# Transposes of the output phase through one PSUM bank, and the youngest chain's potentials in the bank set free

## The chip, the cores and the metric

The kernel runs on one core of a Trainium2 chip. The metric is the device time of one execution in microseconds (us); of the kernel before it was taken three times, and the median counts. The core has five engines that run beside each other, each with its own queue: TensorE (PE, with its weight loads as PEld), VectorE (DVE), ScalarE (ACT), GpSimd (POOL) and SyncE (SP), which issues most DMAs here.

## What is computed

The input is 128 sequences of 64 tokens with 1024 channels. A rank-16 adapter with its own index for each sequence, a causal sigmoid attention and a residual come first. Then a second adapter gives rise to 24 logits for each token; 16 of them are a 4 by 4 matrix that is normalised 50 times by row and by column (the Sinkhorn iterations), and the result mixes the four streams of 256 channels of a token, together with a branch product. All of it is float32.

```python
def step(carry, _):
    u, v = carry
    u = -jax.nn.logsumexp(Z + v[..., None, :], axis=-1)
    v = -jax.nn.logsumexp(Z + u[..., :, None], axis=-2)
    return ((u, v), None)
(u, v), _ = jax.lax.scan(step, (u0, v0), None, length=num_iters)   # 50
...
x_mixed = jnp.einsum('btij,btjc->btic', H_res, x_streams)
y_distributed = jnp.einsum('btc,btn->btnc', y, H_post)
return (x_mixed + y_distributed).reshape(B, T, nC)
```

## The kernel before, in words

Two sequences make a pair (128 rows), four pairs make a group, and there are 16 groups. A first phase (slots 0 to 15) works out, group by group, attention and logits. The output phase (slots 16 to 31; its groups are called groups 0 to 15 here) adds to the input, for each group, two kinds of products and stores the rows.

**The output phase.** A group has four pairs j and two halves of 512 channels. TensorE's `final(g, half)` (L614) works through a half in two quarters, k = 0 with the pairs 0 and 1, k = 1 with the pairs 2 and 3. A quarter is 16 recorded products of L632 (stationary tile `ut`, moving `t2`) and 8 of L640 (`obd`, `av`) into banks 4 to 7, one for each pair. `ut` is made by GpSimd (`spread_u2`, L1343, into one of two buffers `ubuf`), turned by TensorE (`turn_u`, L610, four recorded transposes for a pair j into bank j % 2) and copied out by ScalarE (`turned_u`, L883). VectorE's `add` (L1226) adds a pair's bank to the rows `xt` in place; there are eight adds to a group. SP stores the rows of two pairs (`store_c`, L382) after their last add, and only behind that loads `t2` and `xt` for the group after next (L361, L372).

**The order of the queues.** It is written out by hand. TensorE runs, for each group, `final(g, 0)`, two transposes of the next group, `final(g, 1)`, two transposes of the next group. VectorE and ScalarE divide each group into eight points k = 0 to 7 (`C_PTS`). At a point VectorE runs one add, k // 4 being its half and k % 4 its pair, and then the point's ticks; ScalarE runs the point's ticks and then, at the points 1, 2, 5 and 6, one copy `turned_u` of the next group. The second quarter of a group's first half needs the copies of the pairs 2 and 3, made at the points 5 and 6 of the group before it.

**The ticks.** The Sinkhorn iterations of all 8192 rows run as four chains c = 0 to 3, each of 106 ticks, 9.64 ticks to a slot (`RATE`), chain c from slot 4c + 4 on. A tick is a multiply on VectorE (`k_weigh`, L1067) of a matrix in SBUF by the potentials, a sum (`k_add`, L1074), on ScalarE a logarithm (`k_log`, L773) and an exponential (`k_recip`, L777) which writes the next potentials; the next multiply waits for it. In the output phase the groups 0 to 2 have three chains, 3 to 6 have two, 7 to 10 have chain 3 alone, and the rest have none. A chain has one tick at a point, sometimes two: for chain 3 alone the points with two are 2 and 7 in group 7, 4 in group 8, 1 and 6 in group 9, 2 and 7 in group 10. GpSimd's `spread_u2` for the groups 4, 8 and 12 waits for the end of the chains 1, 2 and 3 (`d_ok`, written by L1137 and L1181), which come at the end of the groups 2, 6 and 10.

**Where the potentials lie.** `uv_bank` gives a chain's bank for a slot; `None` stands for the chain's place in SBUF (`zone`). In the output phase chain 1 has bank 2, chain 2 has bank 3, and chain 3 has SBUF in the slots 16 to 19 (35 multiplies of L1067) and bank 2 from slot 20 on. Banks 0 and 1 are those of the transposes.

Of the kernel before, what the change touches and what calls it, by code (L numbers as in the profile page):

```python
# [27 lines left out]
ACT = mybir.ActivationFunctionType  # L28
# [5 lines left out]
P = 128  # L34
B, T, D = 128, 64, 1024
H, HD, R = 4, 256, 16
NA1, NA2 = 8, 64
NPAIR = B // 2
NGRP = NPAIR // 4
# [11 lines left out]
RATE = 9.64  # L51
A_PTS, C_PTS = 12, 8
PACKED = 8


BRANCH = [0] * 4 + [1] * 4 + [2] * 6 + [0] * 2
# [16 lines left out]
def uv_bank(slot, c):  # L73
    if slot < NGRP:
        return (1, 6, 7, None)[c]
    if c == 3 and slot < 20:
        return None
    return (None, 2, 3, 2)[c]


def uv_places():
# [21 lines left out]
def weighed(n):  # L103
    return n if n < HALF else n - 1


def program(nc, io):
    with ExitStack() as ctx:
        def sb(name, shape, dt=F32):
            return ctx.enter_context(nc.sbuf_tensor(name, shape, dt))  # L110
# [15 lines left out]
        ident = con[:, C_ID:C_ID + P]  # L126
# [64 lines left out]
        ps = ctx.enter_context(nc.psum_tensor("ps", [P, 8, 512], F32))  # L191
# [57 lines left out]
        u_ok = sem("u_ok", 2); ut_mm = sem("ut_mm", 2); ut_ok = sem("ut_ok", 2)  # L249
        f_mm = sem("f_mm", 4); f_ok = sem("f_ok", 4); out_ok = sem("out_ok", 4)  # L250
# [152 lines left out]
        def _(pe):  # L403
# [3 lines left out]
            for w in range(2):  # L407
                for k in range(2):
                    mm = pe.transpose(ps[:, 0, (2 * w + k) * H:(2 * w + k + 1) * H],
                                      bst[:, w, k * P:(k + 1) * P], ident[0:H, 0:H])  # L410
            mm.then_inc(bind_t, 1)
            for h in range(H):
                mm = pe.matmul(ps[:, 1 + h // 2, (h % 2) * HD:(h % 2 + 1) * HD],
                               ident[0:H, h:h + 1].broadcast_to([H, P]), bst[:, 1, :],
                               start=True, stop=True)
            mm.then_inc(vrow, 1)
            pe.wait_ge(a1_scaled, 2)
            for h in range(H):
                for k in range(2):
                    c = (2 * h + k) * P  # L420
                    mm = pe.matmul(ps[:, 3, h * P:(h + 1) * P], a1qk[:, c:c + P], a1c[:, c:c + P],
                                   start=(k == 0), stop=(k == 1))
# [96 lines left out]
            def score(g):  # L519
# [5 lines left out]
                if g == 1:  # L525
                    pe.wait_ge(tc_ev, 16)
                for j in (0, 2, 1, 3) if g >= PACKED else range(4):
                    if g >= PACKED and j == 1:
                        pe.wait_ge(s_mm[u], 4 * body + 2)
# [70 lines left out]
                logit(b)  # L600


            def turn_u(g, k):
                for j in (2 * k, 2 * k + 1):
                    pe.wait_ge(u_ok[j % 2], 2 * g + k + 1)
                    if g or k:

                        pe.wait_ge(ut_ok[j % 2], 2 * g + k)
                    for h in range(H):
                        mm = pe.transpose(ps[:, j % 2, h * P:(h + 1) * P],  # L610
                                          ubuf[:, j % 2, h * P:(h + 1) * P], ident)
                    mm.then_inc(ut_mm[j % 2], 1)

            def final(g, half):  # L614
                u, body = g % 2, g // 2
                if half == 0:
                    pe.wait_ge(t2_in[u], 128 * (body + 1))
                    pe.wait_ge(av_in[u], 16 * (body + 1))
                    pe.wait_ge(ob_ok[u], body + 1)
                for k in range(2):  # L620
                    if half == 0:
                        pe.wait_ge(ut_ok[0], 2 * g + k + 1)
                        pe.wait_ge(ut_ok[1], 2 * g + k + 1)
                    for j in (2 * k, 2 * k + 1):
                        if g or half:

                            pe.wait_ge(f_ok[j], 2 * g + half)
                        for h in range(2):
                            n = 2 * half + h
                            for q in range(2):  # L630

                                pe.matmul(ps[64 * q:64 * q + 64, 4 + j, h * HD:(h + 1) * HD],  # L632
                                          ut[:, u, j, n * P + 64 * q:n * P + 64 * q + 64],
                                          t2[:, u, 2 * j + q, :], start=(h == 0), stop=False,
                                          skip_group_check=True)
                    for h in range(2):
                        n = 2 * half + h
                        for j in (2 * k, 2 * k + 1):
                            rows = slice(32 * j, 32 * j + 32)
                            mm = pe.matmul(ps[:, 4 + j, h * HD:(h + 1) * HD],  # L640
                                           obd[rows, u, n * P:(n + 1) * P],
                                           av[rows, u, n * HD:(n + 1) * HD], start=False,
                                           stop=True, skip_group_check=True)
                            if h == 1:
                                mm.then_inc(f_mm[j], 1)

            for u in range(2):
                pe.wait_ge(q_ok[u], NBODY)
# [3 lines left out]
            def last_weighed():  # L652
                for c, bank in BORROWED:
                    pe.wait_ge(k_w[c], weighed(last_in(c, bank) + 1))
            for k in range(2):
                turn_u(0, k)
            last_weighed()
            for g in range(NGRP):
                for half in range(2):
                    final(g, half)  # L660
                    if g + 1 < NGRP:
                        turn_u(g + 1, half)


        @block.scalar
        def _(act):
# [68 lines left out]
            def magnitude(g, k):  # L735
                u, body = g % 2, g // 2
                act.wait_ge(s_mm[u], 4 * body + (4 if g >= PACKED else 2 * k + 2))
                act.activation(soft[:, u, 2 * k:2 * k + 2, :], scores_of(g, k),
# [136 lines left out]
            def turned_u(g, j):  # L875
                u, b = g % 2, j % 2
                act.wait_ge(ut_mm[b], 2 * g + j // 2 + 1)
                if g >= 2:

                    act.wait_ge(f_mm[j], 2 * g - 2)  # L880
                if g == 0 and j == 0:
                    act.wait_ge(tw_mm, 16)
                act.activation(ut[:, u, j, :], ps[:, b, :], ACT.Copy).then_inc(ut_ok[b], 1)  # L883

            for j in range(4):
                turned_u(0, j)
            for g in range(NGRP):
                for k in range(C_PTS):
                    ticks(NGRP + g, k, C_PTS)
                    if k in (1, 2, 5, 6) and g + 1 < NGRP:  # L890
                        turned_u(g + 1, (1, 2, 5, 6).index(k))


        @block.vector
# [532 lines left out]
```

## Time and profile before

| | us |
|---|---|
| time, median of three runs | 753.52 |
| the three runs | 753.46, 753.52, 754.29 |
| time of the profiled execution | 760.06 |
| its span (first to last instruction) | 758.3 |

| engine | busy, share of the span |
|---|---|
| PE | 534.6 us, 71% |
| PEld | 372.3 us, 49% |
| DVE | 484.4 us, 64% |
| ACT | 326.7 us, 43% |
| POOL | 200.9 us, 26% |

The time of the profiled execution is longer than the median by 6.5 us. All rows come from that execution and count microseconds from the start of its span. A share of the whole span says little here, because the phases have different limits; the output phase lies between 457 and 753 us. In the rows, PEclk is the granted clock of TensorE as a share of full speed: 1.00 is 2.4 GHz and 0.5 is 1.2 GHz. A name such as `zone<-zone,ps` says what is written and what is read; `ps` is PSUM, all other names here are SBUF. In the rows of windows a number in brackets with an x counts instructions, and the last three numbers are PEclk, the busy share of the DMA engines and GB/s. What stands in square brackets at the end of a row is the idle time of the engine before it and what ended it.

### The profile page before, as it was taken

The numbers are of one execution on the slowest core, as the hardware profiler recorded it, in microseconds if no ns is written. First come the engines' busy times: TensorE is split into PE (matmuls) and PEld (weight loads), VectorE is DVE, ScalarE is ACT, GpSimd is POOL, SyncE is SP. The second block draws the span as 40 slices with busy tenths as digits, with TensorE's granted clock in tenths as the row PEclk, the third lists the DMA queues.
The fourth block names the chain that finished last, engine by engine and source line by source line (L and its number), as shares of the span: only waits on it lengthen the run. The fifth ranks groups of instructions, "written<-read, shape, count | busy, mean of one in ns | idle before, by whom it ended". The sixth has DMA issues, their size and how long they took to land.

```text
span 758.3 us, 15023 instructions
## 1 busy us (share of the span) xinstructions
PE 534.6 (71%) x5260; PEld 372.3 (49%) x5260; DVE 484.4 (64%) x1218; ACT 326.7 (43%) x1120; POOL 200.9 (26%) x212
## 2 busy tenths in 40 slices
PE   4386578777885576675464257668678679989996
PEld 3375457655654454454443134334344346656653
DVE  5101223565656856858779867999998998984342
ACT  0023144445544645645647553555445444441110
POOL 0110264223333213303021053122232224444430
PEclk9688567866666875665756559667889788999999
DMA  7987527855651534533426301546768689999997
GB/s 281 363 317 243 187 60 239 284 190 193 208 166 38 172 116 150 183 120 128 128 93 232 121 29 56 203 175 223 267 206 298 241 285 323 376 370 405 408 401 288
DMA packets 92046, 166.19 MB, mean 219 GB/s; under 512 B 12405, under 2 KB 62338, under 8 KB 90882
## 3 DMA queue, kind: packets, MB, share of 16 engines
q1 hardware_dynamic: 86850, 146.70, 55.4%
q0 software_dynamic: 3840, 9.77, 4.0%
q10 hardware_dynamic: 1280, 8.75, 2.9%
q8 instruction: 42, 0.69, 0.4%
q14 instruction: 34, 0.28, 0.1%
HBM read 124.62 MB, written 44.76 MB: 223 GB/s over the span
## 4 chain that ended last, share of the span: by engine, by line
issue 30%; DVE 27%; PE 16%; POOL 9%; ACT 6%; DMA 6%; SPq 5%; DVEq 0%; POOLq 0%; ACTq 0%
DVE zone L1067 11%; DVE zone L1074 7%; DVE xt L1226 6%; PE ps L632 5%; DMA cbuf<-tab_t 3%; PE ps L640 3%; ACT zone L773 2%; ACT ps L777 2%; PE ps L437 2%; POOL mbd L1253 2%; POOL m_g L1244 2%; POOL lg_g L1244 2%; POOL c_g L1244 2%; SPq L361 1%; SPq L300 1%
## 5 line engine op out<-in xcount | busy, mean ns | idle before, releaser
L773 ACT ACTIVATE zone<-zone 128x64 f32<-128x64 f32 x396 | 98.8, 250 | 188.0 <-DVE zone L1074 187.5
L632 PE MATMUL ps<-cbuf 128*64 128x256 f32 x1024 | 144.9, 428 | 49.5 <-ACT cbuf L883 21.2
L1067 DVE TENSOR_TENSOR zone<-zone,ps 128x256 f32<-128x256 f32 x353 | 139.7, 416 | 58.5 <-ACT ps L777 57.2
L1074 DVE TENSOR_REDUCE zone<-zone 128x64 f32<-128x256 f32 x388 | 148.4, 413 | 4.0
L632 PEld LDWEIGHTS ps<-cbuf 128*64 128x64 f32 x1024 | 75.7, 151 | 105.2 <-issue 52.6
L1226 DVE TENSOR_TENSOR xt<-xt,ps 128x512 f32<-128x512 f32 x128 | 85.2, 679 | 51.4 <-PE ps L640 44.0
L1343 POOL TENSOR_TENSOR ubuf<-d_all,u_all 128x512 f32<-128x512 f32 x64 | 66.6, 1065 | 111.9 <-PE ps L610 90.5
L1284 POOL TENSOR_TENSOR prob<-prob,con 128x512 f32<-128x512 f32 x16 | 20.4, 1274 | 285.2 <-ACT prob L757 285.2
L498 PE MATMUL ps<-xt,bt 128*32 128x128 f32 x2048 | 84.7, 342 | 15.4 <-issue 15.4
L498 PEld LDWEIGHTS ps<-xt,bt 128*32 128x32 f32 x2048 | 77.6, 156 | 23.0 <-issue 20.2
L777 ACT ACTIVATE ps<-zone 128x64 f32<-128x64 f32 x357 | 81.2, 228 | 11.2
L640 PE MATMUL ps<-av,obd 32*128 32x256 f32 x512 | 78.0, 425 | 0.0
L640 PEld LDWEIGHTS ps<-av,obd 32*128 32x128 f32 x512 | 46.8, 197 | 31.9 <-issue 27.9
L883 ACT ACTIVATE cbuf<-ps 128x512 f32<-128x512 f32 x64 | 36.5, 585 | 51.2 <-PE ps L610 51.2
L997 DVE SCALAR_TENSOR_TENSOR prob<-ps,soft 128x512 f32<-128x512 f32 x32 | 21.9, 688 | 44.1 <-ACT soft L751 43.9
L545 PE MATMUL ps<-prob,bn 128*32 128x256 f32 x128 | 16.0, 585 | 43.0 <-issue 22.2
L508 PE MATMUL ps<-con,btc 128*128 128x128 f32 x16 | 6.5, 407 | 51.9 <-DVE xb L986 51.9
L477 PE MATMUL ps<-ubuf,cbuf 128*128 128x256 f32 x128 | 41.9, 484 | 0.0
L610 PE MATMUL ps<-con,ubuf 128*128 128x128 f32 x256 | 39.6, 303 | 2.2 <-POOL ubuf L1343 2.2
L1330 POOL TENSOR_TENSOR obd<-o_all,con 128x512 f32<-128x512 f32 x16 | 16.6, 1039 | 82.7 <-PE ps L640 74.9
L610 PEld LDWEIGHTS ps<-con,ubuf 128*128 128x128 f32 x256 | 30.7, 153 | 14.4 <-issue 13.2
L555 PEld LDWEIGHTS ps<-cbd,obd 128*128 128x128 f32 x128 | 26.1, 302 | 16.8 <-DVE obd L1013 9.0
(128 smaller groups left out, 636.3 us busy)
## 6 DMA issues: line engine op xcount, KB each, us to landing
xt<-in_x SPq DMA_DIRECT2D x32, 1024.0 KB, 7.4
xt<-in_xrow SPq DMA_DIRECT2D x32, 1024.0 KB, 8.0
out<-xt SPq DMA_DIRECT2D x32, 1024.0 KB, 6.6
bt<-in_bx SPq DMA_DIRECT2D x256, 64.0 KB
cbuf<-tab_t SPq DMA_DIRECT2D x128, 128.0 KB, 3.8
zone<-in_b2g ACTq DMA_DIRECT2D x2, 2048.0 KB, 10.2
cbuf<-in_a2c ACTq DMA_DIRECT2D x4, 1024.0 KB, 10.6
tab_t<-av SPq DMA_DIRECT2D x8, 512.0 KB
```

Of the source, the lines that this page charges most:

```text
L477: mm = pe.matmul(ps[:, 3, (j - j0) * HD:(j - j0 + 1) * HD], a2_tab[:, c * D + g * P:c * D + (g + 1) * P], wbr[:, k * HD:(k + 1) * HD], sta ...
L498: mm = pe.matmul(ps[32 * j:32 * j + 32, 0, w * P:(w + 1) * P], bt[:, u, w, 32 * j:32 * j + 32, c], xt[:, u, j, c * P:(c + 1) * P], start=( ...
L610: mm = pe.transpose(ps[:, j % 2, h * P:(h + 1) * P], ubuf[:, j % 2, h * P:(h + 1) * P], ident)
L632: pe.matmul(ps[64 * q:64 * q + 64, 4 + j, h * HD:(h + 1) * HD], ut[:, u, j, n * P + 64 * q:n * P + 64 * q + 64], t2[:, u, 2 * j + q, :], s ...
L640: mm = pe.matmul(ps[:, 4 + j, h * HD:(h + 1) * HD], obd[rows, u, n * P:(n + 1) * P], av[rows, u, n * HD:(n + 1) * HD], start=False, stop=T ...
L773: act.activation((lrow if row else lcol)[c], small[c], ACT.Ln).then_inc(k_ln[c], 1)
L777: act.activation(uv_at(c, n), (lrow if row else lcol)[c], ACT.Exp, scale=-1.0).then_inc(k_uv[c], 1)
L1067: dve.tensor_tensor(t4(c), (kr if row else kc)[c] .rearrange("p (t i j) -> p t i j", i=4, j=4), bc(uv_at(c, n - 1).rearrange("p (t j) -> p ...
L1074: dve.tensor_reduce(s4(c), t4(c), AX, ALU.add).then_inc(k_sum[c], 1)
L1226: dve.tensor_tensor(v, v, ps[:, 4 + j, :], ALU.add).then_inc(f_ok[j], 1)
L1244: pool.indirect_dma_start(dst[:, g % 2, :], None, tab, bass.IndirectOffsetOnAxis(idx[:, g, k:k + 1], 0)).then_inc(done[g % 2], 16)
L1343: pool.tensor_tensor(ubuf[:, b, :].rearrange("p (k r j) -> p k r j", r=R, j=H), bc(d_all[:, pair, :].rearrange("p (k j) -> p k j", j=H), 2 ...
```

## The change

`turn_u` turns one pair instead of two, always into bank 0, and waits for the copy of the transpose before it. `final` does one quarter instead of two. TensorE's order becomes quarter, transpose, quarter, transpose, and so on. ScalarE makes its four copies at the points 1, 3, 5 and 6 instead of 1, 2, 5 and 6, all out of bank 0. Chain 3 has its potentials in bank 1 in all slots of the output phase. Nothing is changed in the two buffers `ubuf`, in GpSimd's, VectorE's and SP's order, or in the number of instructions.

```diff
+TURNED = (1, 3, 5, 6)
...
 def uv_bank(slot, c):
     if slot < NGRP:
         return (1, 6, 7, None)[c]
-    if c == 3 and slot < 20:
-        return None
-    return (None, 2, 3, 2)[c]
+    return (None, 2, 3, 1)[c]
...
-            def turn_u(g, k):
-                for j in (2 * k, 2 * k + 1):
-                    pe.wait_ge(u_ok[j % 2], 2 * g + k + 1)
-                    if g or k:
-                        pe.wait_ge(ut_ok[j % 2], 2 * g + k)
-                    for h in range(H):
-                        mm = pe.transpose(ps[:, j % 2, h * P:(h + 1) * P],
-                                          ubuf[:, j % 2, h * P:(h + 1) * P], ident)
-                    mm.then_inc(ut_mm[j % 2], 1)
+            def turn_u(g, j):
+                b = j % 2
+                pe.wait_ge(u_ok[b], 2 * g + j // 2 + 1)
+                if g or j:
+                    pe.wait_ge(ut_ok[1 - b], 2 * g + (j + 1) // 2)
+                for h in range(H):
+                    mm = pe.transpose(ps[:, 0, h * P:(h + 1) * P],
+                                      ubuf[:, b, h * P:(h + 1) * P], ident)
+                mm.then_inc(ut_mm[b], 1)
...
-            def final(g, half):
+            def final(g, half, k):
...
-            for k in range(2):
-                turn_u(0, k)
+            for j in range(4):
+                turn_u(0, j)
             last_weighed()
             for g in range(NGRP):
                 for half in range(2):
-                    final(g, half)
-                    if g + 1 < NGRP:
-                        turn_u(g + 1, half)
+                    for k in range(2):
+                        final(g, half, k)
+                        if g + 1 < NGRP:
+                            turn_u(g + 1, 2 * half + k)
...
-                act.activation(ut[:, u, j, :], ps[:, b, :], ACT.Copy).then_inc(ut_ok[b], 1)
+                act.activation(ut[:, u, j, :], ps[:, 0, :], ACT.Copy).then_inc(ut_ok[b], 1)
...
-                    if k in (1, 2, 5, 6) and g + 1 < NGRP:
-                        turned_u(g + 1, (1, 2, 5, 6).index(k))
+                    if k in TURNED and g + 1 < NGRP:
+                        turned_u(g + 1, TURNED.index(k))
```

## Rows read from the trace of the kernel before

**Rows 1.** Windows by group, 3 to 10: length, busy PE, PEld, DVE, ACT, POOL, PEclk, DMA

```profile
536.60:561.30 24.70, 17.48 (x112) 10.32 (x112) 22.91 (x52) 10.86 (x44) 8.40 (x8) 0.84 0.70 235
561.30:580.60 19.30, 15.71 (x112) 9.34 (x112) 18.00 (x47) 10.63 (x44) 6.15 (x6) 0.91 0.80 282
580.60:604.20 23.60, 17.80 (x112) 10.38 (x112) 21.09 (x47) 11.39 (x45) 6.16 (x6) 0.82 0.73 260
604.20:624.10 19.90, 16.02 (x112) 9.75 (x112) 18.16 (x48) 10.20 (x41) 4.09 (x4) 0.84 0.85 285
624.10:639.50 15.40, 14.81 (x102) 9.35 (x104) 13.51 (x32) 6.53 (x23) 6.36 (x7) 0.82 0.89 316
639.50:654.30 14.80, 14.80 (x122) 9.30 (x120) 13.04 (x28) 6.85 (x25) 7.14 (x8) 1.00 1.02 355
654.30:668.90 14.60, 14.18 (x118) 8.95 (x114) 13.09 (x30) 6.92 (x25) 6.74 (x7) 1.00 0.99 350
668.90:683.40 14.50, 12.85 (x106) 8.10 (x104) 12.49 (x28) 6.38 (x21) 4.37 (x5) 1.00 1.03 398
```

**Rows 2.** Groups of instructions by form from 420 us on: multiplies of SBUF alone

```profile
L1067 DVE TENSOR_TENSOR zone<-zone 128x256 f32<-128x256 f32 x35 | 21.0, 600 | 3.9 <-ACT zone L777 3.9
```

**Rows 3.** Line L1067 from 456 to 562 us: shortest, median, longest in ns

```profile
L1067 DVE TENSOR_TENSOR zone<-zone,ps x60: 358/414/423, 458.6 to 561.2; 128x256 f32<-128x256 f32 x60
L1067 DVE TENSOR_TENSOR zone<-zone x34: 409/419/2977, 470.8 to 561.5; 128x256 f32<-128x256 f32 x34
```

**Rows 4.** Timeline around the longest multiply: start, duration, engine, line

```profile
553.15 0.97 POOL L1335 DMA_INDIRECT av<-tab_av,idx  x1
...
553.53 2.98 DVE L1067 TENSOR_TENSOR zone<-zone 128x256 f32<-128x256 f32 x1
...
554.14 2.07 POOL L1343 TENSOR_TENSOR ubuf<-d_all,u_all 128x512 f32<-128x512 f32 x2
```

**Rows 5.** Timeline of DVE in group 8: four adds

```profile
643.18 0.68 DVE L1226 TENSOR_TENSOR xt<-xt,ps 128x512 f32<-128x512 f32 x1
...
644.64 0.68 DVE L1226 TENSOR_TENSOR xt<-xt,ps 128x512 f32<-128x512 f32 x1
...
646.09 0.68 DVE L1226 TENSOR_TENSOR xt<-xt,ps 128x512 f32<-128x512 f32 x1
...
647.89 0.69 DVE L1226 TENSOR_TENSOR xt<-xt,ps 128x512 f32<-128x512 f32 x1 [0.25 <-PE ps L640]
```

**Rows 6.** Timeline of ACT: a copy before group 7, one in group 8

```profile
624.01 0.58 ACT L883 ACTIVATE cbuf<-ps 128x512 f32<-128x512 f32 x1
...
645.20 0.58 ACT L883 ACTIVATE cbuf<-ps 128x512 f32<-128x512 f32 x1
```

**Rows 7.** Timeline of PE: a quarter after a wait, two transposes and a quarter

```profile
624.69 3.68 PE L632 MATMUL ps<-cbuf 128*64 128x256 f32 x16 [3.88 <-ACT cbuf L883]
628.30 1.79 PE L640 MATMUL ps<-av,obd 32*128 32x256 f32 x8
...
643.82 1.09 PE L610 MATMUL ps<-con,ubuf 128*128 128x128 f32 x8
644.85 1.95 PE L632 MATMUL ps<-cbuf 128*64 128x256 f32 x16
646.72 1.13 PE L640 MATMUL ps<-av,obd 32*128 32x256 f32 x8
```

**Rows 8.** Timeline of POOL: first `ubuf` of the groups 4, 8 and 12

```profile
539.50 2.25 POOL L1343 TENSOR_TENSOR ubuf<-d_all,u_all 128x512 f32<-128x512 f32 x2 [10.64 <-DVE d_all L1181]
...
626.33 2.06 POOL L1343 TENSOR_TENSOR ubuf<-d_all,u_all 128x512 f32<-128x512 f32 x2 [7.20 <-DVE d_all L1181]
...
685.10 2.06 POOL L1343 TENSOR_TENSOR ubuf<-d_all,u_all 128x512 f32<-128x512 f32 x2 [3.29 <-DVE d_all L1181]
```

**Rows 9.** Timeline of DVE: the third add of the groups 7 and 11

```profile
630.12 0.69 DVE L1226 TENSOR_TENSOR xt<-xt,ps 128x512 f32<-128x512 f32 x1 [1.03 <-PE ps L640]
...
688.55 1.28 DVE L1226 TENSOR_TENSOR xt<-xt,ps 128x512 f32<-128x512 f32 x2 [2.33 <-DMA xt<-in_xrow]
```

More of the change, by code:

```diff
@@ L600, in _ @@
                 logit(b)
-            def turn_u(g, k):
-                for j in (2 * k, 2 * k + 1):
-                    pe.wait_ge(u_ok[j % 2], 2 * g + k + 1)
-                    if g or k:
-                        pe.wait_ge(ut_ok[j % 2], 2 * g + k)
-                    for h in range(H):
-                        mm = pe.transpose(ps[:, j % 2, h * P:(h + 1) * P],
-                                          ubuf[:, j % 2, h * P:(h + 1) * P], ident)
-                    mm.then_inc(ut_mm[j % 2], 1)
-            def final(g, half):
+            def turn_u(g, j):
[8 more added lines that the diff above has]
+            def final(g, half, k):
                 u, body = g % 2, g // 2
-                if half == 0:
+                if half == 0 and k == 0:
                     pe.wait_ge(t2_in[u], 128 * (body + 1))
@@ L619, in final @@
                     pe.wait_ge(ob_ok[u], body + 1)
-                for k in range(2):
[L621 to L635, printed above, removed]
+                if half == 0:
+                    pe.wait_ge(ut_ok[0], 2 * g + k + 1)
+                    pe.wait_ge(ut_ok[1], 2 * g + k + 1)
@@ L636, in final @@
+                for j in (2 * k, 2 * k + 1):
+                    if g or half:
+                        pe.wait_ge(f_ok[j], 2 * g + half)
                     for h in range(2):
                         n = 2 * half + h
[L638 to L645, printed above, removed]
+                        for q in range(2):
+                            pe.matmul(ps[64 * q:64 * q + 64, 4 + j, h * HD:(h + 1) * HD],
+                                      ut[:, u, j, n * P + 64 * q:n * P + 64 * q + 64],
+                                      t2[:, u, 2 * j + q, :], start=(h == 0), stop=False,
+                                      skip_group_check=True)
@@ new lines, in final @@
+                for h in range(2):
+                    n = 2 * half + h
+                    for j in (2 * k, 2 * k + 1):
+                        rows = slice(32 * j, 32 * j + 32)
+                        mm = pe.matmul(ps[:, 4 + j, h * HD:(h + 1) * HD],
+                                       obd[rows, u, n * P:(n + 1) * P],
+                                       av[rows, u, n * HD:(n + 1) * HD], start=False,
+                                       stop=True, skip_group_check=True)
+                        if h == 1:
+                            mm.then_inc(f_mm[j], 1)
@@ L654, in last_weighed @@
                     pe.wait_ge(k_w[c], weighed(last_in(c, bank) + 1))
-            for k in range(2):
-                turn_u(0, k)
+            for j in range(4):
+                turn_u(0, j)
             last_weighed()
```

## The prediction

> **What bounds the kernel now.** I read the output phase by groups first, since only it is changed. In groups 3 to 6, as in 0 to 2 ahead of them, VectorE is busy for 89 to 93% of each group and the granted clock of TensorE lies between its two levels, so TensorE waits there: VectorE's queue of adds and ticks sets the pace [rows 1]. In groups 7 to 10, with one chain left, two engines are close to the limit at once: VectorE has 13.04 of 14.80 us busy in group 8 and TensorE 14.80 of 14.80 at full clock [rows 1]. From group 11 on no ticks are left, and loads, quarters and stores follow each other.
>
> The second view is the multiplies of L1067. Those of chain 3 in the slots 16 to 19 read SBUF alone: 35 of them take 21.0 us, a mean of 600 ns [rows 2]. But their median is 419 ns, the same as the 414 ns of those that read the potentials from PSUM; only their longest is 2977 ns, where with PSUM it is 423 ns over 60 of them [rows 3]. The longest one lies beside GpSimd at work, from its gather at 553.15 to the end of two fills of `ubuf` at 556.21; it begins at 553.53 and ends at 556.51 [rows 4]. So a multiply of two SBUF operands stands still while GpSimd works, and one with an operand in PSUM does not.
>
> **The potentials in bank 1.** 35 multiplies at 0.419 us would be 14.7 us in place of 21.0 [rows 2, 3]: 6.3 us less, on the engine that sets the pace of groups 0 to 3. I take all of it, since VectorE's next work is queued behind each one. Bounds: 0 if ScalarE or a product is late next, 6.3 if nothing is. From slot 20 on the chain only changes banks: nothing.
> The Trainium skill (Perfetto Trace Analysis, Optimizing Scalar/DVE Operations) speaks against this half: an operand in PSUM costs VectorE about 125 ns of access against 60 in SBUF. As an estimate that would be 35 times 65 ns, 2.3 us back of the gain, and the sum would end 2.3 us later. By the trace's medians there is no such difference, so the sum has none.
>
> **The transposes one by one.** Count and duration stay. What is new is the wait: transpose j stands in TensorE's queue ahead of a quarter and now waits for ScalarE's copy of transpose j - 1, which ScalarE makes only behind the ticks of point 1, 3, 5 or 6. Queued behind the waiting transpose is the quarter that feeds VectorE's adds two points on: behind the copy at point 1 the quarter for add 4, at point 3 for add 6, at point 5 for the next group's add 0. Before, each transpose had the other bank, and these quarters waited for adds alone.
>
> One such loop at full clock, from the end of a point on VectorE: the copy begins 0.56 us later (644.64 to 645.20) and takes 0.58 [rows 5, 6]; TensorE starts 0.10 us behind a copy (624.01 and 0.58, to 624.69) [rows 6, 7]; four transposes are half of the eight that run from 643.82 to 644.85, 0.51; the quarter runs from 644.85 to 647.86, 3.01 [rows 7]; the add follows at 647.89, 0.03 [rows 5, 7]. Sum 4.79, say 4.8 us.
>
> With one chain a point with one tick takes 1.46 us (643.18 to 644.64 to 646.09) [rows 5], two points 2.92. The loop is 1.9 us longer, so the add is late and VectorE stands. Not every loop is paid: while VectorE waits for add 4, ScalarE has already made the copy of point 3, so the second loop is hidden by the first. A group costs the longer of two paths: A, points 0 and 1, loop, points 4 and 5, loop; or B, points 0 to 3, loop, points 6 and 7. With 1.46 us more for each point with two ticks:
> - Group 7 (two ticks at 2 and 7): A 2.92 + 4.8 + 2.92 + 4.8 = 15.4; B 7.30 + 4.8 + 4.38 = 16.5.
> - Group 8 (at 4): A 2.92 + 4.8 + 4.38 + 4.8 = 16.9; B 13.6.
> - Group 9 (at 1 and 6): A 4.38 + 4.8 + 2.92 + 4.8 = 16.9; B 16.5.
> - Group 10, as 7: 16.5.
>
> Together 66.8 us against 15.4 + 14.8 + 14.6 + 14.5 = 59.3 [rows 1]: **+7.5**. Bounds: 0 if the copies come before they are needed, and 4 times 3 loops of 1.9, +22, if none hides another.
>
> With two chains (groups 3 to 6) two points take on average 5.5, 4.8, 5.9 and 5.0 us, a quarter of each group's length, with the 2.6 us by which the multiply at 553.53 was blocked taken out of group 3 [rows 1, 4]; at full clock the loop fits. At the low level it doesn't: the quarter after a wait at 624.69 took 5.4 us in place of 3.0 [rows 7], which makes a loop of 7.2, and PEclk of 0.82 to 0.91 says that part of this stage runs so [rows 1]. I take 4.2 us, the middle, for a quarter after a wait, so a loop of 6.0; that is 0.5, 1.2, 0.1 and 1.0 us over two points, once in a group: **+2.8** over the four. Bounds 0 and, at 7.2 twice a group, about +15. With three chains two points are longer still: 0.
>
> **Transposes that come earlier in the queue.** The first transpose for a group now stands ahead of the quarter for add 2 of the group before it; it was behind. For groups 4, 8 and 12 its `ubuf` is only begun at 539.50, 626.33 and 685.10, when a chain has ended [rows 8]. Half of the 2.06 us of two fills is 1.03. For group 8: 626.33 + 1.03, 0.1, a transpose of 0.5 to 1.0 and a quarter of 3.0 to 5.4 end at 631.0 to 633.9, where add 2 ran at 630.12 [rows 8, 9]: +0.9 to 3.8, I take +2. For group 12: 685.10 + 1.03 + 0.1 + 0.51 + 3.01 = 689.75 against 688.55: +1.2. For group 4 I take +0.3. Together **+3.5**, bounds 2 and 6.
>
> GpSimd's fills go on two buffers as before and lie beside a quarter, at 1.03 us against 3.01 [rows 7, 8]: nothing, and up to 1 us a group where they are late. SP's loads and stores move with the last adds. In the groups without ticks a copy takes 0.58 us beside a quarter of 3.01 [rows 6, 7], so the waits there are hidden; one transpose more (0.51) stands between a group's load and its last add, twice on the way to the end, and loads that arrive less crowded give some of it back: **+0.5**, bounds -1 and +1.5.
>
> **Sum.** -6.3 + 7.5 + 2.8 + 3.5 + 0.5 = +8.0; I take +7.5, since the gate of group 8 and the first loop of group 7 overlap. Against the profiled execution of 760.06 that is 767.6; the median lies 6.5 us under that execution, and the same change makes it 753.5 + 7.5 = **761.0 us**.
>
> **Rivals.**
> - **Faster: TensorE has its transposes out in time.** If a loop costs no more than two points, only the blocked multiplies and the gate of group 12 count: 753.5 - 6.3 + 1.2 = 748.4. For it: in groups 3 to 6 the loop at full clock fits. Against it: in group 8 TensorE had no idle time at all [rows 1], and 4.8 is over 2.92. It decides in groups 7 to 10, from a loop under some 3 us on.
> - **Slower still: the clock.** More and shorter waits keep TensorE at the low level for longer; one quarter of each group 3 to 10 at 5.4 in place of 3.0 is 8 times 2.4, +19; half of it is hidden at two chains, so 761 + 12 = 773. For it: PEclk under 1 wherever TensorE waits; against it: 1.00 in groups 8 to 10 with small gaps [rows 1].
>   The Trainium skill (TensorE: Matmul & The Clock Gate, A second HAM failure mode: psum-queue depth-cycling) has such a case: idle moments between groups of matmuls as the PSUM banks go round made the clock oscillate. By that rule this rival is what happens; group 8 to 10 at 1.00 do not bear it out so far.
> - **Nothing to measure.** Loops that cost as much as the multiplies give back: about 753.5.
> - **The change doesn't do what it says for VectorE.** If a multiply with one operand in SBUF stood still as well, the 6.3 us would stay: 761 + 6.3 = 767. Against it: 423 ns at most over 60 [rows 3].
>
> **How the numbers follow.** Forecast 0.60, faster rival 0.17, clock 0.12, nothing 0.07, the last 0.04. A measurement of this kernel tells 0.2%, 1.5 us, from no change. So slower 0.60 + 0.12 + 0.04 = 0.76, same 0.07, faster 0.17. The range leaves out the far end of the faster rival and of the clock: 750 to 771. Its low end is the sum with the loops at one chain at a half and those at two chains and the gates of groups 4 and 8 at nothing, 753.5 - 6.3 + 3.7 + 1.2, some 752, and reaches into the faster rival; its high end is the sum with the gates at 6 and the two-chain loops at 10.
>
> **What would show it.** The multiplies of L1067 in slots 16 to 19 at 420 ns at most, and groups 0 to 3 shorter by 6 us together. VectorE idle ahead of L1226, waiting for L640, in groups 7 to 10, where it hardly was; TensorE's L610 waiting for ScalarE's L883; groups 7 to 10 at 16.5 to 17. L610 waiting for L1343 in groups 3, 7 and 11. I am wrong if groups 7 to 10 stay at 14.5 to 15, or if groups 0 to 3 don't get shorter.

## The result and the profile after

The changed kernel takes 778.9 us (median of four runs, 776.42 to 785.56) against 753.9 (753.46 to 755.43) measured beside it: a ratio of 1.034, with a 95% interval of 1.027 to 1.041. The direction was forecast, the size was not: +25 us where +7.5 was predicted, and outside the range of 750 to 771. Executions of this kernel fall into a fast and a slow state, and all ratios are of the fast ones alone, while medians are of all. The profiled execution took 777.27 us with a span of 775.5, so between the two profiled executions lie 17.2 us; the one of before lay 6.2 us over the median of 753.9, the one of after 1.6 under its own.

The windows by stage show where the time went. First the kernel before, then the changed one; the stretches are groups 0 to 3, 4 to 6, 7 to 10, 11, and 12 to 15, with the columns of [rows 1]. The first stretch begins with the first add, and every group ends with the end of its last add.

```profile
457.40:561.30 103.90, 72.73 (x448) 42.20 (x448) 96.98 (x239) 51.55 (x209) 25.06 (x24) 0.79 0.52 183
561.30:624.10 62.80, 49.53 (x336) 29.47 (x336) 57.25 (x140) 32.22 (x127) 16.40 (x16) 0.85 0.79 275
624.10:683.40 59.30, 56.65 (x438) 35.70 (x440) 52.14 (x114) 26.69 (x91) 24.62 (x24) 0.95 0.98 354
683.40:696.00 12.60, 12.37 (x102) 7.64 (x98) 6.61 (x12) 1.75 (x4) 5.17 (x5) 1.00 1.04 404
696.00:752.90 56.90, 53.44 (x432) 32.98 (x432) 20.56 (x33) 6.94 (x13) 17.43 (x17) 1.00 0.98 380
```

```profile
454.50:555.10 100.60, 69.27 (x426) 40.34 (x428) 90.53 (x239) 50.85 (x208) 23.93 (x24) 0.78 0.53 188
555.10:623.60 68.50, 52.88 (x338) 30.66 (x338) 55.05 (x141) 32.17 (x127) 17.52 (x17) 0.82 0.73 255
623.60:698.70 75.10, 64.67 (x464) 38.47 (x460) 52.21 (x114) 26.81 (x91) 24.73 (x24) 0.91 0.83 292
698.70:715.20 16.50, 14.89 (x106) 8.80 (x106) 6.70 (x13) 2.40 (x4) 5.23 (x7) 0.90 1.01 374
715.20:769.80 54.60, 53.33 (x428) 32.29 (x424) 20.51 (x32) 7.20 (x12) 17.37 (x17) 1.00 0.96 359
```

Groups 0 to 3 are 3.3 us shorter, groups 4 to 6 longer by 5.7, groups 7 to 10 by 15.8, group 11 by 3.9, the last four shorter by 2.3: together +19.8, the stretch from the first add to the last going from 295.5 to 315.3 us. In groups 7 to 10 VectorE does the same work (52.1 and 52.2 us) in 16 us more. TensorE shows 8 us more busy time, at a granted clock of 0.91 in place of 0.95; part of that is only that 464 of its products fall into this window and not 438.

Ahead of the first add there is one cost more, which the windows leave out. The four transposes of group 0 now wait for each other's copies. Two of the four are shown, before (one row) and in the changed kernel, where the other two have the second one's wait of 0.78 us:

```profile
448.93 2.03 PE L610 MATMUL ps<-con,ubuf 128*128 128x128 f32 x8 [1.97 <-POOL ubuf L1343]
```

```profile
443.29 1.09 PE L609 MATMUL ps<-con,ubuf 128*128 128x128 f32 x4 [1.97 <-POOL ubuf L1342]
445.16 1.09 PE L609 MATMUL ps<-con,ubuf 128*128 128x128 f32 x4 [0.78 <-ACT cbuf L882]
```

From the first transpose to the first add it is 8.5 us before (448.93 to 457.43) and 11.2 in the changed kernel (443.29 to 454.53): +2.7. With the 0.3 us by which the end behind the last add is longer the change costs 22.8 us in the profile. Only 17.2 show between the two spans, because the first phase, the same program in both, happened to end 5.6 us earlier in the profiled execution of the changed kernel.

The line of the multiplies in the changed kernel (shortest, median, longest in ns, groups 0 to 3) answers to [rows 3]: all 94 read PSUM, and none is longer than 422 ns.

```profile
L1066 DVE TENSOR_TENSOR zone<-zone,ps x94: 362/414/422, 455.7 to 555.4; 128x256 f32<-128x256 f32 x94
```

The waits of the changed kernel from 623 to 699 us (total, times, longest) name the loop: VectorE's adds (L1225) wait for the quarters (L638), and the transposes (L609) wait for ScalarE's copies (L882). The middle line is their weight loads, for which the profile names no cause.

```profile
DVE xt L1225 <- PE ps L638: 18.1, 9, 3.5
PEld ps L609 <- issue: 15.7, 15, 2.5
PE ps L609 <- ACT cbuf L882: 10.4, 8, 2.1
```

One turn of the loop, in group 7, on three engines: the copy of point 3 on ScalarE, what TensorE does with it, and the add for it on VectorE.

```profile
636.54 0.58 ACT L882 ACTIVATE cbuf<-ps 128x512 f32<-128x512 f32 x1
```

```profile
637.27 0.92 PE L609 MATMUL ps<-con,ubuf 128*128 128x128 f32 x4 [1.41 <-ACT cbuf L882]
638.11 3.29 PE L630 MATMUL ps<-cbuf 128*64 128x256 f32 x16
641.33 1.13 PE L638 MATMUL ps<-av,obd 32*128 32x256 f32 x8
```

```profile
635.98 0.68 DVE L1225 TENSOR_TENSOR xt<-xt,ps 128x512 f32<-128x512 f32 x1
...
642.50 0.69 DVE L1225 TENSOR_TENSOR xt<-xt,ps 128x512 f32<-128x512 f32 x1 [3.53 <-PE ps L638]
```

From the end of the point on VectorE (635.98) the copy begins 0.56 us later and TensorE starts 0.15 us behind its end, nearly as predicted. But TensorE had been idle for 1.41 us, and transpose and quarter take 5.2 us, from 637.27 to 642.46; the prediction had 0.51 and 3.01. The loop is 6.5 us instead of 4.8, and VectorE, with two points of work to lay into it, stands for 3.53.

Not every such wait brings the low level. In group 9 a transpose came after 2.10 idle us, and it and the first part of its quarter ran as at full clock:

```profile
672.41 0.63 PE L609 MATMUL ps<-con,ubuf 128*128 128x128 f32 x4 [2.10 <-ACT cbuf L882]
672.97 1.95 PE L630 MATMUL ps<-cbuf 128*64 128x256 f32 x16
```

### The profile page after: what moved, and what is told of

Read it like the earlier page. It is cut to its first block, busy times and chain, and to the rows that moved or that the text cites. A ratio compares the mean times of both kernels' runs of the same rounds, so it can differ in the third digit from the quotient of the medians.

```text
span 775.5 us, 15024 instructions
## 1 busy us (share of the span) xinstructions
PE 534.1 (69%) x5260; PEld 366.0 (47%) x5260; DVE 476.3 (61%) x1218; ACT 326.7 (42%) x1120; POOL 201.7 (26%) x212
## 4 chain that ended last, share of the span: by engine, by line
issue 29%; PE 29%; DVE 20%; POOL 9%; ACT 8%; SPq 3%; DMA 3%; DVEq 0%; POOLq 0%; ACTq 0%
PE ps L630 12%; DVE zone L1066 7%; PE ps L638 6%; DVE zone L1073 5%; DVE xt L1225 4%; PE ps L609 4%; ACT zone L772 3%; ACT ps L776 2%; PE ps L436 2%; POOL mbd L1252 2%; POOL m_g L1243 2%; POOL c_g L1243 2%; ACT cbuf L882 2%; POOL lg_g L1243 1%; SPq L299 1%
## 5 line engine op out<-in xcount | busy, mean ns | idle before, releaser
L1066 DVE TENSOR_TENSOR zone<-zone,ps 128x256 f32<-128x256 f32 x388 | 151.6, 415 | 62.4 <-ACT ps L776 61.3
L630 PE MATMUL ps<-cbuf 128*64 128x256 f32 x1024 | 150.7, 446 | 0.0
L1225 DVE TENSOR_TENSOR xt<-xt,ps 128x512 f32<-128x512 f32 x128 | 85.4, 680 | 82.9 <-PE ps L638 82.8
L630 PEld LDWEIGHTS ps<-cbuf 128*64 128x64 f32 x1024 | 78.4, 158 | 53.0 <-issue 32.3
L776 ACT ACTIVATE ps<-zone 128x64 f32<-128x64 f32 x392 | 89.2, 228 | 12.3
L609 PE MATMUL ps<-con,ubuf 128*128 128x128 f32 x256 | 49.1, 323 | 63.3 <-ACT cbuf L882 57.0
L497 PE MATMUL ps<-xt,bt 128*32 128x128 f32 x2048 | 78.1, 323 | 15.0 <-issue 14.9
L497 PEld LDWEIGHTS ps<-xt,bt 128*32 128x32 f32 x2048 | 71.7, 152 | 21.7 <-issue 19.6
L638 PE MATMUL ps<-av,obd 32*128 32x256 f32 x512 | 75.2, 412 | 0.0
L609 PEld LDWEIGHTS ps<-con,ubuf 128*128 128x128 f32 x256 | 31.9, 160 | 86.2 <-issue 78.6
L882 ACT ACTIVATE cbuf<-ps 128x512 f32<-128x512 f32 x64 | 37.5, 586 | 56.2 <-PE ps L609 56.2
L638 PEld LDWEIGHTS ps<-av,obd 32*128 32x128 f32 x512 | 45.6, 193 | 32.1 <-issue 28.5
```

The source lines that it names most:

```text
L497: mm = pe.matmul(ps[32 * j:32 * j + 32, 0, w * P:(w + 1) * P], bt[:, u, w, 32 * j:32 * j + 32, c], xt[:, u, j, c * P:(c + 1) * P], start=( ...
L609: mm = pe.transpose(ps[:, 0, h * P:(h + 1) * P], ubuf[:, b, h * P:(h + 1) * P], ident)
L638: mm = pe.matmul(ps[:, 4 + j, h * HD:(h + 1) * HD], obd[rows, u, n * P:(n + 1) * P], av[rows, u, n * HD:(n + 1) * HD], start=False, stop=T ...
L776: act.activation(uv_at(c, n), (lrow if row else lcol)[c], ACT.Exp, scale=-1.0).then_inc(k_uv[c], 1)
L882: act.activation(ut[:, u, j, :], ps[:, 0, :], ACT.Copy).then_inc(ut_ok[b], 1)
L1066: dve.tensor_tensor(t4(c), (kr if row else kc)[c] .rearrange("p (t i j) -> p t i j", i=4, j=4), bc(uv_at(c, n - 1).rearrange("p (t j) -> p ...
```

## The experiments

Time comparisons of this kernel are wide. Executions of the kernel before, run beside the experiments, lie between 748 and 764 us, and in the profiled ones the first transpose of the output phase begins between 438.9 and 449.7 us although the first phase is the same program everywhere. So the lengths of the stages in the profile are read first, each kernel's from one execution, and the times beside them. The stages vary too: where a stage is the same program in several kernels, its length differs by up to 1.7 us in groups 0 to 3 and up to 2.7 us in groups 4 to 6 between the kernels of the table. The table has the stages in us; "start" is the time from the first transpose to the first add, which "first to last add" doesn't contain.

| kernel | start | groups 0-3 | 4-6 | 7-10 | 11 | 12-15 | first to last add | ratio to before (95%) |
|---|---|---|---|---|---|---|---|---|
| before | 8.5 | 103.9 | 62.8 | 59.3 | 12.6 | 56.9 | 295.5 | 1 |
| changed | 11.2 | 100.6 | 68.5 | 75.1 | 16.5 | 54.6 | 315.3 | 1.034 (1.027 to 1.041) |
| one bank, potentials as before | 11.3 | 103.4 | 68.3 | 80.3 | 16.3 | 54.8 | 323.2 | 1.031 (1.020 to 1.042) |
| new order, two banks | 7.1 | 104.7 | 61.3 | 61.5 | 14.8 | 55.1 | 297.4 | 1.002 (0.997 to 1.006) |
| chain 2 in SBUF too | 7.4 | 108.4 | 66.4 | 58.4 | 12.5 | 57.8 | 303.4 | 1.003 (0.997 to 1.009) |
| early copies | 11.9 | 99.1 | 60.5 | 63.2 | 14.8 | 56.3 | 294.0 | 1.003 (0.999 to 1.008) |
| early copies, potentials as before | 11.9 | 104.9 | 60.5 | 63.1 | 16.4 | 54.7 | 299.6 | 1.010 (1.005 to 1.014) |
| waits of 7-10 filled | 11.4 | 102.3 | 65.8 | 70.0 | 14.8 | 56.8 | 309.7 | 1.025 (1.014 to 1.036) |
| waits of 4-10 filled | 11.2 | 100.6 | 65.2 | 70.0 | 14.8 | 55.9 | 306.5 | 1.029 (1.022 to 1.037) |
| two banks from group 4 | 11.4 | 101.2 | 63.0 | 61.8 | 14.8 | 54.7 | 295.5 | 1.009 (1.005 to 1.013) |
| pairs from group 4 | 11.6 | 101.0 | 60.8 | 58.6 | 12.7 | 58.3 | 291.4 | 0.996 (0.991 to 1.000) |
| that, and early copies to group 3 | 11.4 | 99.6 | 63.1 | 58.0 | 12.5 | 57.3 | 290.5 | 1.000 (0.996 to 1.004) |

Below, "output phase" is the column from the first to the last add.

**The two halves of the change.** Only the bank for the potentials taken back:

```diff
-    return (None, 2, 3, 1)[c]
+    if c == 3 and slot < 20:
+        return None
+    return (None, 2, 3, 2)[c]
```

> The transposes go one by one through bank 0 as in the change, but chain 3 keeps its potentials in SBUF in slots 16 to 19 and in bank 2 after, as in the kernel before. Theory (the wait for the copy is the loss, the bank for the potentials a gain of about 6 us): slower than the changed kernel by 4 to 7 us, some 30 us over the kernel before, with multiplies of L1066 up to 3 us long again. Rival (the potentials in bank 1 are themselves a loss, or no gain): as the changed kernel or faster than it.

The loss is all there: 784.1 us, 1.031. By its times it can't be told from the changed kernel, so the expected 4 to 7 us more are not shown. Its groups 0 to 3 are 2.8 us longer, with multiplies of SBUF operands up to 1572 ns; the rest of its longer phase is in group 9, where its clock was lower (0.75 in place of 0.95). The half that loses is the one bank for the transposes; what the other half is worth, this run leaves open.

**The order with two banks.** Transposes back in the banks 0 and 1 in turn, each waiting for the copy before last, the rest of the new order as it is, and the potentials as before:

```diff
-                if g or j:
-                    pe.wait_ge(ut_ok[1 - b], 2 * g + (j + 1) // 2)
+                if g or j >= 2:
+                    pe.wait_ge(ut_ok[b], 2 * g + j // 2)
...
-                    mm = pe.transpose(ps[:, 0, h * P:(h + 1) * P],
+                    mm = pe.transpose(ps[:, b, h * P:(h + 1) * P],
...
-                act.activation(ut[:, u, j, :], ps[:, 0, :], ACT.Copy).then_inc(ut_ok[b], 1)
+                act.activation(ut[:, u, j, :], ps[:, b, :], ACT.Copy).then_inc(ut_ok[b], 1)
```

> The new order (quarter, transpose, quarter, transpose; copies at points 1, 3, 5, 6), but the transposes have the banks 0 and 1 in turn and chain 3 its places of before. Theory (the loss is the wait for the copy of the transpose just before): within 4 us of the kernel before, since each transpose waits only for the copy of the transpose before last. Rival (the loss is the order: transposes stand ahead of quarters, wait for GpSimd, and break the runs of quarters): 15 us or more over the kernel before.

1.002 (0.997 to 1.006): the loss is gone, so the wait for the copy just before was it, and not the order. The waits of this run from 615 to 677 us have no wait of a transpose for a copy among the longest; one of a transpose is left, for GpSimd's first fill for group 8:

```profile
PEld ps L611 <- POOL ubuf L1344: 7.6, 3, 6.9
...
PE ps L611 <- POOL ubuf L1344: 6.5, 1, 6.5
```

Of groups 7 to 10 it stretches group 7 alone, to 18.6 us, and holds up add 2 there by 4.3. Group 11, with the same wait for group 12, is 2.2 us longer than before.

**The later copy by itself.** The kernel before with its second copy at point 3:

```diff
-                    if k in (1, 2, 5, 6) and g + 1 < NGRP:
-                        turned_u(g + 1, (1, 2, 5, 6).index(k))
+                    if k in (1, 3, 5, 6) and g + 1 < NGRP:
+                        turned_u(g + 1, (1, 3, 5, 6).index(k))
```

> The kernel before, with ScalarE's second copy at point 3 in place of 2 and nothing else changed. Theory: no change within 2 us, since with two banks the transposes have time until then. Rival (the later copy is itself the loss): 8 us or more over the kernel before.

0.994 (0.988 to 1.000): no loss. With two banks this copy can come a point later at no cost.

**Copies one point earlier.** The changed kernel, with one number list changed:

```diff
-TURNED = (1, 3, 5, 6)
+TURNED = (0, 2, 4, 6)
```

> The changed kernel with ScalarE's copies at the points 0, 2, 4 and 6 in place of 1, 3, 5 and 6, so that three points instead of two lie between a copy and the add that its loop feeds. Theory (the loop from copy to add is longer than the points it has): groups 7 to 10 take 62 to 68 us in place of 75.1, groups 3 to 6 lose their waits, 10 to 15 us under the changed kernel. Rival (one bank costs by itself, whenever it is copied): within 4 us of the changed kernel.

The output phase takes 294.0 us, groups 7 to 10 take 63.2, groups 4 to 6 lose nothing; the time is 759.41 us, 1.003. In the groups one bank is not dear by itself; ahead of the first add it still is, with 11.9 us against 8.5. What is dear in the groups is a loop of copy, transpose, quarter and add that has two points to fit in where it needs three.

**The clock inside the waits.** The changed kernel with work for TensorE laid into the waits of groups 7 to 10, six transposes of the identity into bank 2, which chain 1 has left and nobody reads there:

```diff
                 b = j % 2
+                if 8 <= g <= 11 and j:
+                    for _ in range(6):
+                        pe.transpose(ps[:, 2, 0:P], ident, ident)
                 pe.wait_ge(u_ok[b], 2 * g + j // 2 + 1)
```

> The changed kernel with six transposes of the identity into bank 2, which nobody reads, ahead of each waiting transpose j = 1, 2, 3 of groups 8 to 11 (turned during groups 7 to 10): about 1 us of TensorE work laid into the wait. Theory (half of the loss in these groups is the low clock behind each wait): granted clock 1.00 over groups 8 to 10, all quarters there at about 3.0 us, groups 7 to 10 in 66 to 69 us in place of 75.1. Rival (the loop alone, at whatever clock): 75 us or more, since the added work lengthens it.

TensorE of this run in group 7, with the added transposes on L606:

```profile
638.62 0.88 PE L606 MATMUL ps<-con 128*128 128x128 f32 x6
640.13 0.63 PE L612 MATMUL ps<-con,ubuf 128*128 128x128 f32 x4 [0.64 <-ACT cbuf L885]
640.69 1.95 PE L633 MATMUL ps<-cbuf 128*64 128x256 f32 x16
642.57 1.13 PE L641 MATMUL ps<-av,obd 32*128 32x256 f32 x8
```

And its windows for the groups 7 to 10, with PEclk in the third column from the end:

```profile
627.60:645.80 18.20, 16.34 (x134) 10.60 (x132) 13.56 (x31) 6.41 (x23) 5.97 (x6) 1.00 0.89 312
645.80:662.30 16.50, 15.83 (x128) 10.17 (x126) 13.12 (x29) 6.92 (x25) 6.39 (x8) 1.00 0.94 326
662.30:681.90 19.60, 18.30 (x150) 11.86 (x148) 13.05 (x28) 6.83 (x25) 7.41 (x8) 1.00 0.90 319
681.90:697.60 15.70, 15.25 (x124) 9.84 (x122) 12.49 (x28) 6.52 (x21) 4.98 (x5) 1.00 0.92 298
```

The clock stays at 1.00, 2.4 GHz, transpose and quarter take 3.6 us again (640.13 to 643.70), and the four groups take 70.0 us instead of 75.1, though TensorE has more to do. So of the 15.8 us there some 5.1 are the low clock behind the waits, and 10.7 are the loop itself, with the wait for the fill of group 8 and whatever the added work costs. The 5.1 is a difference of two executions: the run with one bank alone took 80.3 us there without the filler, the next run 70.0 again with it. The times (1.025 against 1.034, with intervals that overlap) don't tell the two kernels apart.

The same for groups 4 to 6 as well (the condition begins at `5 <= g`):

> The changed kernel with the added transposes of the identity ahead of the waiting transposes j = 1, 2, 3 in groups 4 to 10 instead of 7 to 10 alone. Theory (with two chains the loop fits at full clock and is lost at the low one): granted clock above 0.95 over groups 4 to 6, which take 64 to 66 us together in place of 68.5 in the changed kernel; groups 7 to 10 in 70 us again. Rival (the loop is too long at two chains at any clock): 68 us or more in groups 4 to 6.

Groups 7 to 10 take 70.0 us again. Groups 4 to 6 take 65.2 in place of 68.5, which looks as expected, but the run before took 65.8 there, at a clock of 0.84 and with no filler in them: what the filler is worth in groups 4 to 6 is not shown. The clock there is 0.90, below the expected 0.95; behind the filler waits of 2.33 and 2.57 us were left, and the first parts of the quarters after them took 3.60 and 2.98 us.

**What the bank for the potentials is worth.** Without the loops it can be seen: the early copies with chain 3 back in SBUF (the diff of the first experiment on top of early copies):

> The changed kernel with the copies at the points 0, 2, 4 and 6, and chain 3 back in SBUF in slots 16 to 19 (bank 2 after). Against the run with early copies alone it takes away only the bank for the potentials, in a kernel without loops in groups 0 to 3. Theory (35 multiplies stand still beside GpSimd, and VectorE sets the pace): groups 0 to 3 take 103 to 106 us in place of 99.2, the other groups as there. Rival (the bank gives nothing, and groups 0 to 3 are shorter for other reasons): 98 to 100.5.

Groups 0 to 3 take 104.9 us against 99.1 with the bank, all other stages differ by less than 2 us, and the ratio goes from 1.003 to 1.010; the two intervals overlap. The multiplies in this run and, below, in the run with the bank:

```profile
L1068 DVE TENSOR_TENSOR zone<-zone,ps x60: 360/416/423, 454.0 to 557.7; 128x256 f32<-128x256 f32 x60
L1068 DVE TENSOR_TENSOR zone<-zone x33: 411/421/1933, 466.2 to 554.6; 128x256 f32<-128x256 f32 x33
```

```profile
L1066 DVE TENSOR_TENSOR zone<-zone,ps x94: 359/414/422, 455.8 to 554.0; 128x256 f32<-128x256 f32 x94
```

So the bank gives 5.8 us where little else holds VectorE, and the predicted 6.3 is nearly right. VectorE's busy time in groups 0 to 3 shows the same: 91.1 us with the bank, 96.8 without.

The suspected cost made larger, in the kernel before, with chain 2 in SBUF too:

```diff
-    return (None, 2, 3, 2)[c]
+    return (None, 2, None, 2)[c]
```

> The kernel before, with chain 2 in SBUF as well throughout the output phase: 67 more multiplies of two SBUF operands in slots 16 to 22. Theory (such a multiply stands still while GpSimd works, 0.18 us a multiply on average in the kernel before, all on the path): 8 to 14 us over the kernel before, a handful of multiplies of 1 to 3 us, none of the rest over 430 ns. Rival (the stalls lie beside other waits): within 2 us.

The multiplies of that run from 448 to 625 us, SBUF alone and with PSUM:

```profile
L1067 DVE TENSOR_TENSOR zone<-zone 128x256 f32<-128x256 f32 x97 | 52.5, 564 | 7.8 <-ACT zone L777 7.7
...
L1067 DVE TENSOR_TENSOR zone<-zone,ps 128x256 f32<-128x256 f32 x51 | 21.1, 415 | 3.4 <-ACT ps L777 3.4
```

97 multiplies at 564 ns lose 14 us against 419 ns each, 8 more than the 35 of [rows 2], and the output phase is 7.9 us longer in the profile. The time doesn't show it: 1.003, with an interval of -0.3 to +0.9%. The stage supports the theory, just under the 8 to 14 us that it expected; the time is inconclusive.

**Two banks again as soon as one is free.** Chain 1 ends before group 3, and with chain 3 in bank 1 nobody uses bank 2 after it:

```diff
+def turned_bank(g, j):
+    return 2 * (j % 2) if g >= 4 else 0
...
-                if g or j:
+                if g >= 4 and (g > 4 or j >= 2):
+                    pe.wait_ge(ut_ok[b], 2 * g + j // 2)
+                elif g or j:
                     pe.wait_ge(ut_ok[1 - b], 2 * g + (j + 1) // 2)
...
-                    mm = pe.transpose(ps[:, 0, h * P:(h + 1) * P],
+                    mm = pe.transpose(ps[:, turned_bank(g, j), h * P:(h + 1) * P],
...
-                act.activation(ut[:, u, j, :], ps[:, 0, :], ACT.Copy).then_inc(ut_ok[b], 1)
+                act.activation(ut[:, u, j, :], ps[:, turned_bank(g, j), :], ACT.Copy).then_inc(ut_ok[b], 1)
```

> The changed kernel, but from group 4 on, when chain 1 has ended and left bank 2, the transposes go through the banks 0 and 2 in turn; chain 3 stays in bank 1. Theory: groups 4 to 10 take their times of the kernel before (19.3, 23.6, 19.9, 15.4, 14.8, 14.6, 14.5) within 2 us each, and the output phase is 2 to 6 us shorter than in the kernel before, since groups 0 to 3 keep the gain of the bank. Rival (the order of quarters and transposes loses): 5 us or more over the kernel before.

The loops are gone from groups 4 to 10 (63.0 and 61.8 us; group 7 alone is long, 18.8, again with the wait for the fill of group 8). But the output phase is no shorter than before, and the time is 1.009: the expected gain did not come, since groups 7 and 11 gave back what groups 0 to 3 had won, and the start, with one bank, is 2.9 us longer.

With the order of quarters and copies of before from group 4 on:

```diff
-                        if g + 1 < NGRP:
+                        if g + 1 < NGRP and g < 3:
                             turn_u(g + 1, 2 * half + k)
+                    if g + 1 < NGRP and g >= 3:
+                        for k in range(2):
+                            turn_u(g + 1, 2 * half + k)
...
-TURNED = (1, 3, 5, 6)
+TURNED = ((1, 3, 5, 6), (1, 2, 5, 6))
...
-                    if k in TURNED and g + 1 < NGRP:
-                        turned_u(g + 1, TURNED.index(k))
+                    if k in TURNED[g >= 3] and g + 1 < NGRP:
+                        turned_u(g + 1, TURNED[g >= 3].index(k))
```

> As the run with two banks from group 4 on, and from there also the order of the kernel before: two quarters, then two transposes, copies at points 1, 2, 5 and 6. Theory: as that run, and without the waits of TensorE for GpSimd's first fill of the groups 8 and 12 (0 to 4 us): output phase 3 to 8 us shorter than in the kernel before, time 0.5 to 1% under it.

Group 7 is back at 14.6 us, group 11 at 12.7, and the output phase takes 291.4. The time is 753.33 us, 0.9955 (0.9914 to 0.9997), just under the kernel before. With early copies for groups 1 to 3 on top (`TURNED = ((0, 2, 4, 6), (1, 2, 5, 6))`):

> The run with pairs from group 4 on, and the copies of groups 1 to 3 at the points 0, 2, 4 and 6 while there is one bank. Theory: groups 0 to 2 take 76.5 us as in the run with early copies in place of 78.3, the rest as in the run with pairs: output phase 288 to 292 us against 295.5 in the kernel before, time 0.4 to 1.2% under it. Rival: no faster than the kernel before within 0.2%.

Groups 0 to 2 take 75.9 us and the output phase 290.5, but the time is 1.000 (0.996 to 1.004). A version that is surely faster than the kernel before was not found. Both versions win 4 to 5 us between the first and the last add and lose some 3 of them again at the start, where the transposes of group 0 still go through one bank (11.6 and 11.4 us against 8.5); what is left is within what the first phase varies by. Two banks for these four transposes, with the rest as it is, were not tried.

**The transposes that wait for a fill.** The run with the filled waits of groups 7 to 10, with the first transpose for groups 4, 8 and 12 behind the second quarter again:

```diff
                         final(g, half, k)
-                        if g + 1 < NGRP:
+                        if g in (3, 7, 11) and half == 0:
+                            for j in (0, 1)[:2 * k]:
+                                turn_u(g + 1, j)
+                        elif g + 1 < NGRP:
                             turn_u(g + 1, 2 * half + k)
```

> The run with the filled waits of groups 7 to 10, and in groups 3, 7 and 11 the first transpose for groups 4, 8 and 12 behind the second quarter instead of ahead of it. Theory (ahead of the quarter it waits for GpSimd's first fill after the end of a chain, and VectorE's third add with it): group 7 takes 16 to 17 us in place of 18.2, group 11 takes 12.5 to 13.8 in place of 14.8, and VectorE no longer waits over 1 us ahead of the third add in them. Rival (those waits come from the loop of copies): both as in the run with the filled waits, within 0.5 us.

A miss in both groups. There are two executions, of 784.56 and 772.9 us, and the profile is of the first, so it settles little. Group 11, at a clock of 1.00 in both kernels, took 14.6 us in place of 14.8: the wait ahead of add 2 fell from 3.3 to 1.7 us, and the one ahead of add 4 rose from 2.2 to 3.6, where the two transposes now stand together. Here the wait moved rather than went. Group 7 took 20.8, its first quarters at the low clock, and tells nothing of the gate.

## Why the prediction was right in direction and wrong in size

- **The potentials in bank 1, -6.3.** Right in mechanism and, with early copies, nearly in size (5.8). In the changed kernel VectorE's busy time in groups 0 to 3 fell by that much (96.98 to 90.53 us), but the groups gained only 3.3: its idle time rose from 6.9 to 10.0 us, since its adds now wait for quarters too (3.5 us behind the first add, before hardly any). The bound "0 if ScalarE or a product is late next" named what happened, and the "0" for loops with three chains was too low. The run with the one bank alone doesn't measure the bank's share: its SBUF multiplies stood still for less in that execution (93.1 us busy).
- **VectorE's cost of a PSUM operand.** The medians stay at 414 against 419 to 422 ns: the trace again shows no dearer access, against the estimate from the Trainium skill (Perfetto Trace Analysis, Optimizing Scalar/DVE Operations).
- **The loop with one chain, +7.5: the term that failed.** Groups 7 to 10 lost 15.8, where 9.5 were predicted with the +2 for the gate of group 8. The loop was found, with its place and the engines in it; two banks, or copies one point earlier, take it away. Its turn was priced at full clock, 4.8 us, because groups 8 to 10 ran at 1.00 before. But the change itself puts idle stretches ahead of such transposes, and the turn shown above took 6.5. From add 0 to the next group's add 0 the changed kernel took 18.7 and 20.0 us in groups 7 and 8, at clocks of 0.91 and 0.83, and 17.0 and 16.5 in groups 9 and 10, at 1.00; the paths gave 16.5, 16.9, 16.9 and 16.5. So the paths are right where the clock held, and the price is wrong where it fell. With the clock held by filler, the four groups still take 70.0 us where paths and gate gave 68.8.
- **The loop with two chains, +2.8.** 2.3 of it are for groups 4 to 6, which lost 5.7. VectorE's adds wait 7.9 us for quarters there, before none. The clock was 0.82 in place of 0.85, but how much of the loss comes from it stays open: the runs with and without filler there took 65.2 and 65.8 us, at 0.90 and 0.84.
- **The start, not in the sum.** The four transposes of group 0 ahead of the first add were counted for nothing. One bank costs 2.7 us there, three waits of 0.78 for copies and a slower quarter.
- **The gates, +3.5.** Group 11 lost 3.9 where 1.2 was predicted; the transpose waited 1.61 us and the quarter's first part behind it took 3.57 us in place of 1.95. The same order at a clock of 1.00 in group 11 (early copies, or filled waits) took 14.8 us, a loss of 2.2; so of the surplus 1.7 are again the clock. For group 8 the gate doesn't show in the changed kernel, because a quarter at the low clock covered it; where the loops are gone it costs group 7 3 to 4 us.

```profile
701.57 0.66 PE L609 MATMUL ps<-con,ubuf 128*128 128x128 f32 x4 [1.61 <-POOL ubuf L1342]
702.16 3.57 PE L630 MATMUL ps<-cbuf 128*64 128x256 f32 x16
```

- **The last groups, +0.5.** They took 2.3 less. Before, TensorE waited 2.4 us there for `t2` and VectorE 3.9 for `xt`; in the changed kernel neither waits for a load. No experiment takes this apart.
- **The rivals.** The clock was named, with 773 us and a chance of 0.12, and the measured 778.9 lies nearer to it than to the forecast: it joined the forecast's loop rather than replace it. The rule cited for it (the Trainium skill, TensorE: Matmul & The Clock Gate, A second HAM failure mode: psum-queue depth-cycling) is borne out: 0.91 over groups 7 to 10 with the waits, 1.00 with them filled, though not each wait brings the low level. The faster rival is refuted by the 18.1 us for which VectorE waits for quarters, and the rival that one SBUF operand is enough to stand still by the 94 multiplies of which none took more than 422 ns.
- **The range.** Its high end, 771, took the two-chain loops at 10 and left the one-chain loops at their middle, though a bound of +22 had been worked out for them; that bound was needed.
- **The sum.** -3.3, +5.7, +15.8, +3.9, -2.3, +2.7 at the start and 0.3 at the end make +22.8 in the profile; the medians say +25.0, and the 2.2 between them are less than executions of one kernel differ by.

## What to carry to other kernels

A buffer less turns a wait for the copy before last into a wait for the last one. Follow that wait round its whole loop through every queue, and compare the loop with the work that the bound engine has inside it; moving the copies one point earlier took away most of the loss here (1.034 to 1.003) without a second buffer. Price the loop at the clock that the change will leave, not at the one that the trace of before shows: here the waits that it made lowered the clock. And look at the first turn, ahead of the steady state, where nothing covers the wait.

## What the runs showed of the hardware

- TensorE idle for 1.41 us, and then a transpose and a quarter of 5.2 us in place of 3.6; six added transposes, 0.88 us of work in such a wait, and the granted clock stood at 1.00 for 70 us. But after another idle stretch, of 2.10 us, a transpose and the first part of its quarter took 0.63 and 1.95 us as at full clock.
- A VectorE multiply of two SBUF operands beside GpSimd stood still for up to 2.56 us (2.98 against 0.42) [rows 4]; with one operand in PSUM none of 94 was longer than 422 ns. In the kernel before, 25 of the 35 multiplies of SBUF alone had no GpSimd instruction beside them, and none of these took longer than 427 ns; of the other ten six took more than 450.
- The first phase is the same program in all kernels here, and the first transpose behind it began anywhere from 438.9 to 449.7 us in the profiled executions: a spread larger than most effects measured.
